# Graph network, build of the count matrix: bucket ends loaded by eights into ScalarE's registers

**Profile.** How to read it: one execution, slowest core, us unless ns; L and a number is a source line. 1 busy time by engine, 2 the same in 40 slices (tenths; PEclk the granted TensorE clock), 3 DMA queues, 4 the chain that set the end, 5 groups by cost and what they waited for, 6 DMA issues and landing times. The chain is left out here.

```text
span 7845.1 us, 125434 instructions
## 1 busy us (share of the span) xinstructions
PE 5711.2 (73%) x34027; PEld 3835.3 (49%) x34027; DVE 5776.2 (74%) x14388; ACT 2890.7 (37%) x6390; POOL 2771.5 (35%) x2848
## 2 busy tenths in 40 slices
PE   4777777777756676667740388869999977777779
PEld 4555555555532222222220277744455566666669
DVE  6888888888869998776769999981102277777779
ACT  0222222222237778545530288850000033333312
POOL 0577777777762260000000000000000066666643
PEclk9666766556669999899975699989999999999989
DMA  3233333333347766399949766638777777777776
GB/s 112 86 104 104 104 104 104 101 104 104 104 90 174 175 176 178 118 361 412 377 172 423 296 215 215 214 110 271 246 248 253 220 194 196 201 200 201 199 154 216
DMA packets 1025359, 1498.36 MB, mean 191 GB/s; under 512 B 110297, under 2 KB 701678, under 8 KB 1011260
## 3 DMA queue, kind: packets, MB, share of 16 engines
q1 hardware_dynamic: 764484, 1183.12, 46.5%
q0 software_dynamic: 85536, 167.71, 8.2%
q10 hardware_dynamic: 174682, 139.54, 6.4%
HBM read 1070.80 MB, written 419.13 MB: 190 GB/s over the span
## 5 line engine op out<-in xcount | busy, mean ns | idle before, releaser
L798 POOL DMA_INDIRECT bucketed<-arena,wide x1563 | 1526.7, 977 | 729.6 <-issue 714.1
L2302 PE MATMUL psum<-wide,arena 128*128 x4160 | 802.1, 333 | 300.7 <-DVE arena L2353 295.0
L2215 POOL DMA_INDIRECT arena<-table,src_i x832 | 813.7, 978 | 458.7 <-PE psum L2316 281.4
L2302 PEld LDWEIGHTS psum<-wide,arena 128*128 128x128 f32 x4160 | 650.2, 204 | 441.1 <-issue 375.1
L993 PE MATMUL psum<-arena 128*128 128x512 bf16 x2304 | 656.4, 416 | 287.3 <-DVE arena L938 220.8
L686 PE MATMUL psum<-w_edge,arena 128*128 128x256 f32 x1568 | 839.0, 634 | 0.0
L2353 DVE TENSOR_SCALAR arena<-wide,tile_first 128x128 f32 x2080 | 520.9, 298 | 300.6 <-ACT psum L2254 139.3
L1759 PE MATMUL psum<-sums,arena 128*128 128x129 f32 x4802 | 602.8, 281 | 140.5 <-DVE arena L1749 140.5
L691 PE MATMUL psum<-arena 128*128 128x49 bf16 x1568 | 351.6, 224 | 471.3 <-ACT wide L715 409.6
L938 DVE TENSOR_SCALAR arena<-sums 128x512 bf16<-128x512 int16 x2304 | 671.7, 361 | 0.0
L715 ACT CAST wide<-psum 49x49 f16<-49x49 f32 x1568 | 311.0, 198 | 966.1 <-PE psum L693 801.6
(11 more groups left out here) (501 smaller groups left out, 11805.0 us busy)
## 6 DMA issues: line engine op xcount, KB each, us to landing
arena<-halved SPq DMA_DIRECT2D x441, 384.0 KB, 3.7
arena<-adjacency SPq DMA_DIRECT2D x98, 1568.0 KB, 7.8
adjacency<-wide SPq DMA_DIRECT2D x588, 256.0 KB
arena<-adjacency SPq DMA_DIRECT2D x196, 640.0 KB, 3.9
arena<-adjacency SPq DMA_DIRECT2D x111, 768.0 KB, 7.9
halved<-arena SPq DMA_DIRECT2D x147, 384.0 KB, 7.8
wide<-bucketed ACTq DMA_DIRECT2D x208, 256.0 KB
arena<-bucketed SPq DMA_DIRECT2D x416, 128.0 KB
```

The source lines that it names most:

```text
L798: e.indirect_dma_start(bucketed, bass.IndirectOffsetOnAxis(ap=places[k][0:size, c:c + 1], axis=0), rows[k][0:size, c, :], None).then_inc(s ...
L2215: e.indirect_dma_start(ring[:, k, c, :], None, table, bass.IndirectOffsetOnAxis(ap=src_i[:, chunk:chunk + 1], axis=0)).then_inc(s_got[k], 16)
L2302: e.matmul(flat[:, ds((chunk & 3) * 512 + 2048, P)], lhsT=hot[:, i % 8, :], rhs=table_in[:, ds(tile * P, P)], start=False, stop=True, skip ...
```

**Timings so far.**

| | us |
|---|---|
| median of 3 runs | 7857.8 (7850.95 to 7862.56) |
| profiled execution: own time | 7846.96 |
| profiled execution: span | 7845.1 |
| busy in the span: TensorE (PE) | 5711.2 |
| busy in the span: VectorE (DVE) | 5776.2 |
| busy in the span: ScalarE (ACT) | 2890.7 |

**Task.**

```python
edge_index = jnp.stack([src, dst])
h = jnp.maximum(_layernorm(x, axis=-1), 0.0)
x = x + _L0_gnn_ref(h, edge_index, ...)
# in _L0_gnn_ref
src, dst = (edge_index[0], edge_index[1])
agg = jax.ops.segment_sum(x[src], dst, num_segments=N_NODES)
h = (1.0 + GIN_EPS) * x + agg
# in _L2_gnn_ref, three times
agg = jax.ops.segment_sum(x[src], dst, num_segments=N_NODES)
cnt = jax.ops.segment_sum(jnp.ones((src.shape[0],), x.dtype), dst, num_segments=N_NODES)
mean = agg / jnp.maximum(cnt, 1.0)[:, None]
```

**Patch.** ScalarE loads the ends of eight buckets with one load, whenever the bucket's number is a multiple of eight, rather than seven and six of each 13 in turn. That makes 80 loads rather than 98: 79 of eight values and a last one of five. Each now starts at a column that is a multiple of eight. The waits, the copies, the clears and the work of the other engines are as before.

```diff
@@ -1008,13 +1008,13 @@
                 @block.scalar
                 def _(e):
                     for b in range(BUCKETS):
-                        k, g = (b + 1) % BANKS, b % GROUPS
-                        if g in (0, 7):
+                        k = (b + 1) % BANKS
+                        if b % 8 == 0:
                             _, end = nc.values_load_multi_w_load_instructions(
-                                ends_row[:, b:b + (7, GROUPS - 7)[g == 7]], engines=(ENG.Activation,), min_val=1, max_val=HITS + AHEAD,
+                                ends_row[:, b:min(b + 8, BUCKETS)], engines=(ENG.Activation,), min_val=1, max_val=HITS + AHEAD,
                                 skip_runtime_bounds_check_because=reason)
                         e.wait_ge(s_stored[k], 16 * (b // BANKS) + 16)
-                        e.wait_ge(s_used, at_least_zero(end[g % 7]))
+                        e.wait_ge(s_used, at_least_zero(end[b % 8]))
                         e.copy(stage[:, k, :], psum[:, k, :]).then_inc(s_staged, 1)
                         e.wait_ge(s_staged, b + 1)
                         e.copy(psum[:, k, :], blank[:, :]).then_inc(s_clear, 1)
```

**Outcome.** The edit saved 0.54% of the run time.

| | us |
|---|---|
| before, median of 5 runs | 7857.8 (7850.95 to 7862.56) |
| after, median of 5 runs | 7818.57 (7809.99 to 7820.91) |
| ratio, 95% interval | 0.9946 (0.9934 to 0.9958) |
| profiled execution after: own time, span | 7820.91, 7819.0 |

A forecast was written before the change was run, and what follows sets the result against it. It took ScalarE, nearly full with its loads, to bound the build, TensorE and VectorE following. 31 us saved less some 4 us for longer loads, with VectorE's limit and shorter aligned loads cancelling, gave 27 us: 7831 us, between 7804 and 7852 us.

The forecast's parts named there:

- ScalarE was nearly full and its idle time was register loads: Count-matrix build: 168 us idle ahead of ScalarE's copies and clears read mostly as register loads, 185 us over the build.
- eighteen loads fewer are worth 31 us: ScalarE in the build: 80 loads instead of 98, at most 1.74 us each, saving 31 us.
- a load costs a mostly fixed time with some 35 ns per value: ScalarE's register loads: mostly fixed time plus 35 ns per value, so the longer loads give back some 4 us.
- a load from a multiple of eight may be shorter: ScalarE's loads: starting at a multiple of eight may shorten them, taken to cancel the part lost to VectorE; no separate size.
- VectorE, with 84 us of slack, would become the limit: Build, 2400 to 3200 us: part of the saving is lost where VectorE becomes the limit; no size given.
- the load might stretch with eight values and the kernel end slower: ScalarE's loads: each stretches to 3.131 us, 250 us instead of 185 us, ending near 7920 us; chance of slower 0.05.
- The sum, 27 us faster, 7831 us: Whole kernel: 31 us saved less some 4 us, VectorE's loss and shorter loads cancelling; chance of faster 0.72.

**Why the prediction came near, and which of its steps failed.**

The main cause: with the change, ScalarE's register loads start at columns that are multiples of four and hold whole fours, and so take 0.841 us at the median instead of 1.891 us. All loads together fell from 184.7 to 65.6 us on an engine that set the pace of the build. The build became 41 us shorter, because TensorE's own row then took over: with ScalarE's loads as after the change, cutting TensorE's register loads took another 61 us off the build, and leaving out 194 us of VectorE's work took 4 us. With 98 loads again, as many as before, but all from multiples of four, the kernel took 7812.72 us, the same gain; with 81 loads, 79 of them of eight values from odd columns, it took 7883.07 us, longer than before the change.

- **That ScalarE was nearly full and its idle time was register loads: right.** The idle time was filed under TensorE's product, but in the trace of before 120.7 of the 150.4 us idle ahead of the copies from 2400 to 3200 us stand at the 86 copies with a load in front of them. Shorter loads made the build shorter at once, and longer ones made it longer.
- **That eighteen loads fewer are worth 31 us: this step failed.** It priced a load at 1.74 us, wherever it starts, and counted the idle time of all copies for that; ahead of the copies behind a load it is 1.40 us each. At the new length eighteen more loads add 4.1 us to ScalarE, 69.7 instead of 65.6 us, and the kernel with them took 7812.72 us against 7818.57 us: no loss that can be told from none.
- **That a load costs a mostly fixed time with some 35 ns per value: wrong.** That estimate compared the least time of a load on TensorE with one on ScalarE and left the start column out. Eight values took 0.841 us from a multiple of eight and 2.572 us from columns 3, 11, 19 and so on.
- **That a load from a multiple of eight may be shorter: right, but taken as a small term that cancels a loss.** It is nearly the whole effect, as the run with 98 such loads shows. Eighty loads became 1.065 us shorter on average (184.7 us over 98 against 65.6 us over 80), 85 us in sum, a term that the forecast did not size. The trace of before could have shown it: its 25 loads that happened to start at a multiple of four had a median of 1.307 us, the other 73 of 2.007 us.
- **That VectorE, with 84 us of slack, would become the limit: wrong engine.** With 194 us of VectorE's work left out, the kernels with the loads of before and of after both gained some 20 us and stayed 42 us apart; their builds became 5.7 and 3.8 us shorter. With TensorE's register loads cut from sixteen values to four (median 1.607 to 0.628 us), the changed kernel fell to 7748.99 us, and only then was VectorE busy for 199.9 of 200 us. That run also removed three of four register instructions that pick a product's bank, but the products within a group of four kept their pace, 0.224 and 0.216 us at the median; what shrank was the step from the last product before a load to the first behind it, from 2.12 to 1.00 us at the median. With VectorE's work and TensorE's loads both cut, the two forms of ScalarE's loads were 110 us apart, 7808.33 and 7698.6 us. So TensorE's row of products and loads took up the saving first, and VectorE is the next limit, 61 us of build further on.
- **That the load might stretch with eight values and the kernel end slower: that path exists.** It was reached with columns 3, 11, 19 and so on, and there it cost 27 us over the kernel before, not 62.
- **The sum, 27 us faster, 7831 us: near the 39 us measured by luck, two errors against each other.** The saving on ScalarE was sized at 27 us instead of 119 us, and the share that passes through was taken as nearly all instead of a third. The idle time ahead of the copies behind a load fell by less than 119 us, from 139.7 to 36.2 us over the build: 0.468 us of a load at the median runs while the clear before it is still at work, and some of these copies wait for TensorE after their load. The idle time ahead of the other copies but the last rose from 38.0 to 95.6 us and took back 58 us of that.

For the choice of the limit, the Trainium skill, Perfetto Trace Analysis, section Identifying the Most-Contended Engine, takes the occupancy of VectorE and ScalarE as it stands, and for TensorE the share of weight loads and the arithmetic done rather than matmul time. In the changed kernel VectorE stood at 94%, TensorE's products at 73% and its weight loads at 28% of the build's middle 800 us. The runs differ from what these shares suggest: TensorE was the limit, through register loads that count in none of them.

What stays open: how the 110 us divide between TensorE's relief and VectorE's, since TensorE alone was not relieved with the loads of before; and whether TensorE's register instructions are what keeps sixteen products at 4.3 us when they are half as wide, since no run left these out at half width.

**What to carry to other kernels.**

A register load takes its place in its engine's order of instructions and counts in no busy time: list the loads by line and by duration, and where an engine's idle time recurs as often as a load does, price the load there, less what runs beside the instruction before it, whatever the wait is filed under. Let such loads start at a multiple of four 32-bit values and hold whole fours; the number of loads matters less than that. Before a saving on one engine is passed on to the time, work out each other engine's own row with its loads and gaps, not its busy share: the next limit may be the engine that looks 73% busy.

**What the runs showed of the hardware.**

- The start column and the number of values set how long a register load from SBUF takes. On ScalarE eight values took 0.841 us at the median from a multiple of eight and 2.572 us from columns 3, 11, 19 and so on; four took 0.600 us; six or seven from a multiple of four took 1.307 us, longer than eight. The one load of five values took 0.844 us, as long as eight. TensorE took 1.607 us for sixteen from a multiple of sixteen and 0.628 us for four from a multiple of four.
- Of the loads from other columns, those of six values took longer than those of seven: from columns one past a multiple of four, for one, 2.186 us against 1.891 us. No run explains this.
- The Trainium skill, Runtime: NRT & Kernel Launch, section Instruction fetch mechanics, gives about 200 ns for each register that such a load fills, in its case from HBM. The loads here, from SBUF, differ from it on both sides: 105 ns a register in the loads of eight from a multiple of eight, 322 ns from columns 3, 11, 19 and so on. By a price per register alone the change would have gained nothing, as 637 values are loaded either way.
- The Trainium skill, DMA: Bandwidth & Descriptors, section Latency and other measured facts, gives some 600 ns as the floor of such a load. The least here are 307 ns for four values and 537 ns for eight, both below it.
- Products of 512 columns started 0.220 us apart at the upper level of TensorE's granted clock and 0.427 us at the lower one; products of 256 columns, each behind two register instructions and a weight load, started 0.217 us apart at both.
